# A decoder layer on one core: an opening in another order, and late projections split on GpSimd

## The diff under test

The loads that the cross-attention needs soon go from ScalarE's queue into SyncE's, behind the opening loads, and nine small ones of them into the late group. Nine bf16 matmuls on a tile of ones run ahead of the first projection. The eight early projections run in a row, each in a bank of its own, then the first four value projections in banks 4 and 5. ScalarE issues the stores of the first part of the first four jobs. The last two inputs are loaded after the first stacks have landed, and the parts have five buffers in place of four. For the eight late jobs ScalarE copies the raw projection to SBUF, and GpSimd splits it there, in place of VectorE. The reload of a stack waits for a unit's last scores in place of its last products. Two small constants of the expert stage are made on VectorE in the last units, in place of the opening.

```diff
-        QK_BANK = [(4, 5, 0, 1)[n % 4] if n < EARLY_JOBS else 7 for n in range(QK_JOBS)]
+        QK_BANK = [(4, 5, 0, 1, 2, 3, 6, 7)[n] if n < EARLY_JOBS else 7 for n in range(QK_JOBS)]
-        V_BANK = [6 + m % 2 for m in range(V_JOBS)]
+        V_BANK = [4 + m % 2 if m < 4 else 6 + m % 2 for m in range(V_JOBS)]
...
+            load_weight(sp, 0)
+            load_input(sp, 0)
+            load_weight(sp, 1)
+            load_input(sp, 1)
+            load_weight(sp, 2)
+            sp.dma_start(ident[:, :], t["ident"]).then_inc(loaded["const_loaded"], 16)
+            soon = [(w_in[n][:, :, :], t[n].rearrange("(c p) n -> p c n", p=P)) for n in ("cwk", "cwv")]
...
+                for dst, src in soon:
+                    sp.dma_start(dst, src).then_inc(loaded["soon_loaded"], 16)
...
+                for part in range(0 if n >= 4 else 1, 3):
...
+                    elif n >= EARLY_JOBS:
+                        sp.wait_ge((late_mid, late_low)[part - 1], n - EARLY_JOBS + 1)
...
             load_group(0, 0)
-            load_input(2)
-            load_input(3)
             sp.wait_ge(stack_loaded[0], 16 * LOADS)
+            load_input(sp, 2)
+            load_input(sp, 3)
...
-                    sp.wait_ge(probs_used, u * STEPS + (STEPS + PR))
+                    sp.wait_ge(scores_ready, u * STEPS + STEPS)
                     load_group(it + 1, unit_slot(k))
...
-                    elif 4 <= n < EARLY_JOBS:
-                        pe.wait_ge(rest_done, n - 3)
...
+                    if m < 2:
+                        pe.wait_ge(rest_done, 1 + m)
...
-                    pe.wait_ge(rest_done, job_of(u - 1) + 1)
+                    pe.wait_ge(raw_done, job_of(u - 1) - EARLY_JOBS + 1)
...
-            for n in range(4):
+            pe.wait_ge(warm_set, 1)
+            for k in range(WARM):
+                pe.matmul(bank[3], ones16[:, :], ones16[:, :].rearrange("p (o q) -> p o q", o=1).to_broadcast([P, 4, P]), start=True, stop=True)
+            for n in range(EARLY_JOBS):
                 for c in range(C2):
                     project(n, c)
             for m in range(4):
-                for c in range(C2):
-                    project(4 + m, c)
                 project_v(m, range(4))
...
-                    if job is not None:
-                        split_rest(job)
...
-                        elif p == 2 and job is not None:
-                            split_mid(job)
-                        elif p == 3 and job is not None:
-                            split_low(job)
...
             for n in range(4):
                 high(n)
+                act.wait_ge(hi_done, n + 1)
+                store_part(act, n, 0)
+            for n in range(4, EARLY_JOBS):
+                high(n)
...
+            def keep_raw(n):
+                act.wait_ge(parts_done if n < EARLY_JOBS + 2 else late_low, n - 5 if n < EARLY_JOBS + 2 else n - EARLY_JOBS - 1)
+                act.activation(rest[:, n % 2, :], bank[QK_BANK[n]], ACT.Copy).then_inc(raw_done, 1)
...
                         high(job_of(u))
+                        keep_raw(job_of(u))
...
+            for n in range(EARLY_JOBS, QK_JOBS):
+                m, raw, three = n - EARLY_JOBS + 1, rest[:, n % 2, :], parts[:, n % PARTS, :, :]
+                pool.wait_ge(raw_done, m)
+                pool.tensor_tensor(raw, raw, three[:, 0, :], ALU.subtract).then_inc(late_rest, 1)
+                pool.wait_ge(late_rest, m)
+                pool.tensor_copy(three[:, 1, :], raw).then_inc(late_mid, 1)
+                pool.wait_ge(late_mid, m)
+                pool.tensor_tensor(three[:, 2, :], raw, three[:, 1, :], ALU.subtract).then_inc(late_low, 1)
```

More of the change, by code:

```diff
@@ L60 @@
 MASK_STEPS = 8
-SOON = 14
-LATE = 6
+SOON = 5
+LATE = 15
 LOADS = len(Q_BLOCKS) + len(K_BLOCKS)
@@ L70 @@
 XW = D + 2
-RING = 4
+RING, PARTS, WARM = 4, 5, 9
 LEAD = 6
@@ L166, in build @@
         qstack1, kstack1 = sb1("qstack1", [P, 2, GH, 512], BF16), sb1("kstack1", [P, GH, S], BF16)
-        parts = sb1("parts", [P, RING, 3, 512], BF16)
+        parts = sb1("parts", [P, PARTS, 3, 512], BF16)
         rest = sb1("rest", [P, 2, 512])
@@ L229, in build @@
         v_ready, v_done, v_zeroed = sem("v_ready"), sem("v_done"), sem("v_zeroed")
-        ones_set = sem("ones_set")
+        ones_set, warm_set = sem("ones_set"), sem("warm_set")
         stack_loaded = [sem(f"stack_loaded{i}") for i in range(2)]
@@ L234, in build @@
         neg_loaded = sem("neg_loaded")
+        raw_done, late_rest, late_mid, late_low = map(sem, ("raw_done", "late_rest", "late_mid", "late_low"))
         scores_ready, probs_ready, probs_used = map(sem, ("scores_ready", "probs_ready", "probs_used"))
@@ L296, in job_of, with store_part, load_input, load_weight @@
             return n if EARLY_JOBS <= n < QK_JOBS else None
-        V_BANK = [6 + m % 2 for m in range(V_JOBS)]
+        V_BANK = [4 + m % 2 if m < 4 else 6 + m % 2 for m in range(V_JOBS)]
         def unit_slot(k):
             return (k // 2) % 2
+        def store_part(eng, n, part):
+            g, w, half = JOBS[n]
+            b, name = g // 2, "qk"[w]
+            layout = {"q": "d (h j s) -> h j d s", "k": "d (j h s) -> h j d s"}[name]
+            kept = part if name == "q" else 2 - part
+            dst = scratch[name][b * 2 + half, kept, :, :].rearrange(layout, h=2, s=512)[g % 2]
+            eng.dma_start(dst, parts[:, n % PARTS, part, :]).then_inc(parts_stored[n % RING], 16)
+        def load_input(eng, g):
+            eng.dma_start(xT[:, :, g * 512:(g + 1) * 512],
+                          t["xT"].rearrange("(c p) n -> p c n", p=P)[:, :, g * 512:(g + 1) * 512]).then_inc(xT_loaded[g], 16)
+        def load_weight(eng, i):
+            n = ("wq", "wk", "wv")[i]
+            eng.dma_start(w_in[n][:, :, :], t[n + "T"].rearrange("(c p) n -> p c n", p=P)).then_inc(w_loaded[i], 16)
         def await_outputs(eng, h):
@@ L318, in _ @@
         def _(sp):
[L319 to L329, removed]
+            load_weight(sp, 0)
[5 more added lines that the diff above has]
+            soon = [(w_in[n][:, :, :], t[n].rearrange("(c p) n -> p c n", p=P)) for n in ("cwk", "cwv")]
+            soon += [(ctxT[:, :, :], t["ctxT"].rearrange("(c p) n -> p c n", p=P)), (cbk[:, :], t["cbk"].rearrange("(h p) -> p h", p=P)),
+                     (rows["cbv"][:, :], t["cbv"].rearrange("(o n) -> o n", o=1).to_broadcast([P, D]))]
+            assert len(soon) == SOON
+            with nc.allow_non_contiguous_dma(reason="small bias vectors go over the partitions"):
+                for dst, src in soon:
+                    sp.dma_start(dst, src).then_inc(loaded["soon_loaded"], 16)
             def load_late():
@@ L335, in load_late @@
                          (xres[:, :, :], t["x"].rearrange("(n p) d -> p n d", p=P))]
+                late += [(block8[:, :], t["block8"]), (iota[:, :], t["iota"]), (slots[:, :], t["slots"]),
+                         (cbq[:, :], t["cbq"].rearrange("(h p) -> p h", p=P)), (wg[:, :, :], t["wg"].rearrange("(c p) n -> p c n", p=P)),
+                         (bg[:, :], t["bg"].rearrange("(o n) -> o n", o=1).to_broadcast([P, NE]))]
+                late += [(rows[n][:, :], t[n].rearrange("(o n) -> o n", o=1).to_broadcast([P, D])) for n in ("cbo", "gamma", "beta")]
                 assert len(late) == LATE
@@ L341, in store_parts @@
             def store_parts(n):
[L342 to L345, removed]
+                if n >= RING:
+                    sp.wait_ge(parts_stored[n % RING], 48 * (n // RING))
+                for part in range(0 if n >= 4 else 1, 3):
                     if part == 0:
                         sp.wait_ge(hi_done, n + 1)
+                    elif n >= EARLY_JOBS:
+                        sp.wait_ge((late_mid, late_low)[part - 1], n - EARLY_JOBS + 1)
                     elif part == 1:
@@ L353, in store_parts @@
                         sp.wait_ge(parts_done, n - 3)
-                    kept = part if name == "q" else 2 - part
-                    dst = scratch[name][b * 2 + half, kept, :, :].rearrange(layout, h=2, s=512)[g % 2]
-                    sp.dma_start(dst, parts[:, n % RING, part, :]).then_inc(parts_stored[n % RING], 16)
+                    store_part(sp, n, part)
             def load_group(pair, slot):
@@ L705, in rank @@
                 if g == 0:
-                    pe.wait_ge(constants_done, 2)
+                    pe.wait_ge(constants_done, 1)
                 for i in range(4):
@@ L930, in split_rest @@
                     dve.wait_ge(low_done, min(n - 1, 4))
-                dve.tensor_tensor(rest[:, n % 2, :], bank[QK_BANK[n]], parts[:, n % RING, 0, :], ALU.subtract).then_inc(rest_done, 1)
+                dve.tensor_tensor(rest[:, n % 2, :], bank[QK_BANK[n]], parts[:, n % PARTS, 0, :], ALU.subtract).then_inc(rest_done, 1)
             def split_mid(n):
                 dve.wait_ge(rest_done, n + 1)
-                dve.tensor_copy(parts[:, n % RING, 1, :], rest[:, n % 2, :]).then_inc(mid_done, 1)
```

(29 more changed lines are left out.)

## What the kernel has to compute

```python
def _L0_attn_ref(x, Wq, Wk, Wv):
    N, S, D = x.shape              # 2, 1024, 256
    H, hd = 16, 16
    q = (x @ Wq.T).reshape(N, S, H, hd).transpose(0, 2, 1, 3)
    k = (x @ Wk.T).reshape(N, S, H, hd).transpose(0, 2, 1, 3)
    v = (x @ Wv.T).reshape(N, S, H, hd).transpose(0, 2, 1, 3)
    energy = jnp.einsum('nhqd,nhkd->nhqk', q, k)
    attn = jax.nn.softmax(energy / jnp.sqrt(jnp.float32(hd)), axis=3)
    out = jnp.einsum('nhql,nhld->nhqd', attn, v)
    return out.transpose(0, 2, 1, 3).reshape(N, S, D)

x = _layernorm(x + _L0_attn_ref(x, Wq, Wk, Wv))
x = _layernorm(x + cross_attention(x, ctx, mask, ...))
x = _layernorm(x + experts(x, ...))
```

## Where the time went without the edit

| | us |
|---|---|
| median of three runs | 840.7 |
| the profiled execution | 841.91 |
| its span | 840.1 |
| TensorE busy (matmuls) | 711.0 (85%) |
| VectorE busy | 622.3 (74%) |
| ScalarE busy | 487.1 (58%) |
| GpSimd busy | 271.8 (32%) |
| mean of a 128x512 exponential on ScalarE | 0.595 |
| mean of a row maximum on VectorE | 1.219 |

### Its profile

How to read it: one execution, slowest core, us unless ns; L and a number is a source line. 1 busy time by engine, 2 the same in 40 slices (tenths; PEclk the granted TensorE clock), 3 DMA queues, 4 the chain that set the end, 5 groups by cost and what they waited for, 6 DMA issues and landing times.

```text
span 840.1 us, 14957 instructions
## 1 busy us (share of the span) xinstructions
PE 711.0 (85%) x4794; PEld 332.3 (40%) x4824; DVE 622.3 (74%) x1078; ACT 487.1 (58%) x982; POOL 271.8 (32%) x241
## 2 busy tenths in 40 slices
PE   6689999999999989999998879888688888778800
PEld 3442222322222222222222245465377566567600
DVE  3497888877888788787876559999547455589755
ACT  2116677777777667777777744543436466457621
POOL 8000400000000189794002143545602654434411
PEclk9898999999999999999999998998779999899965
DMA  7756131040310589897000082000232333413121
GB/s 197 182 123 125 42 72 43 10 86 20 77 38 14 107 241 264 269 256 209 1 1 1 1 291 110 2 2 26 77 108 62 108 96 87 143 53 91 59 100 50
DMA packets 51171, 80.75 MB, mean 96 GB/s; under 512 B 16468, under 2 KB 35415, under 8 KB 49689
## 3 DMA queue, kind: packets, MB, share of 16 engines
q1 hardware_dynamic: 37065, 44.91, 19.9%
q0 software_dynamic: 9952, 31.29, 12.2%
q10 hardware_dynamic: 4080, 3.61, 1.7%
HBM read 48.21 MB, written 33.11 MB: 97 GB/s over the span
## 4 chain that ended last, share of the span: by engine, by line
PE 56%; DVE 23%; DMA 6%; issue 6%; ACT 5%; SPq 2%; POOL 1%; another core or an unknown queue 1%; DVEq 1%; ACTq 0%; POOLq 0%
PE bank L544 12%; PE bank L536 12%; PE quad L517 11%; PE quad L870 6%; DVE rowmax L961 5%; PE bank L887 4%; DMA kstack<-k_parts 3%; PE bank L468 2%; DVE sc L1068 2%; DVE hl L1184 2%; DVE max L1064 2%; ACT probs L1486 2%; DVE sum L1076 1%; DMA qstack<-q_parts 1%
## 5 line engine op out<-in xcount | busy, mean ns | idle before, releaser
L961 DVE TENSOR_REDUCE rowmax<-quad 128x1 f32<-128x1024 f32 x256 | 303.0, 1219 | 75.8 <-PE quad L517 75.1
L1486 ACT ACTIVATE probs<-bank 128x512 f32<-128x512 f32 x512 | 284.0, 595 | 113.6 <-PE bank L536 110.9
L536 PE MATMUL bank<-qstack,kstack 98*128 98x512 bf16 x512 | 193.4, 386 | 11.2 <-ACT probs L1486 9.5
L517 PE MATMUL quad<-kstack,qstack 96*128 96x512 bf16 x512 | 177.8, 387 | 15.7 <-DVE rowmax L961 6.7
L870 PE MATMUL quad<-xbT,w 128*128 128x128 bf16 x1104 | 121.7, 224 | 29.1 <-DVE hl L1184 16.8
L544 PE MATMUL bank<-probs,v_all 128*32 128x512 f32 x1024 | 138.2, 608 | 0.0
L536 PEld LDWEIGHTS bank<-qstack,kstack 98*128 98x128 bf16 x512 | 48.8, 97 | 190.2 <-ACT probs L1486 163.4
L870 PEld LDWEIGHTS quad<-xbT,w 128*128 x1104 | 91.2, 100 | 58.5 <-issue 43.3
L1607 ACT ACTIVATE hid<-quad,b 128x128 f32<-128x128 f32 x184 | 52.5, 369 | 65.6 <-PE quad L870 41.7
L517 PEld LDWEIGHTS quad<-kstack,qstack 96*128 96x128 bf16 x512 | 48.5, 99 | 77.1 <-DVE rowmax L961 39.3
L1824 POOL DMA_INDIRECT y_tokens<-ysb,dest x46 | 49.0, 1066 | 82.3 <-DVE ysb L1198 75.6
(11 more groups left out here) (184 smaller groups left out, 928.3 us busy)
## 6 DMA issues: line engine op xcount, KB each, us to landing
xb<-x_sorted SPq DMA_DIRECT2D x46, 129.0 KB
x_sorted<-blank POOLq DMA_DIRECT2D x6, 774.0 KB, 9.0
w1raw<-in_w POOLq DMA_DIRECT2D x8, 512.0 KB, 6.2
w2raw<-in_w POOLq DMA_DIRECT2D x8, 512.0 KB, 6.5
w_split<-w1two POOLq DMA_DIRECT2D x8, 512.0 KB, 5.7
w_split<-w2two POOLq DMA_DIRECT2D x8, 512.0 KB, 4.1
w<-w_split SPq DMA_DIRECT2D x16, 256.0 KB, 5.6
w<-w_split SPq DMA_DIRECT2D x4, 1024.0 KB, 11.7
```

The lines of the kernel that those rows point to most:

```text
L517: mm = pe.matmul(bank[2 * (p % 2) + e], q, kstack[slot][0:MAXROW, j, e * 512:e * 512 + 512], start=True, stop=True)
L536: mm = pe.matmul(bank[4 + i % 2], kstack[slot][0:KROWS, j, kt * P:kt * P + P], qstack[slot][0:KROWS, half, j, :], start=True, stop=True)
L961: dve.tensor_reduce(rowmax[:, k % 2, p:p + 1], quad[:, 2 * (p % 2):2 * (p % 2) + 2, :].rearrange("p a n -> p (a n)"), AX_X, ALU.max).then_ ...
L1486: act.activation(probs[:, i % PR, :], bank[4 + i % 2], ACT.Exp, scale=INV4).then_inc(probs_ready, 1)
```

## Measured

The edit hardly moved the run time (-0.35%).

With the change the kernel takes 839.27 us, the median of 20 runs (836.54 to 841.38), against 841.71 of the kernel before (20 runs, 836.79 to 845.88). The ratio is 0.9965, 95% interval 0.9952 to 0.9979: 2.9 us faster by this ratio (the two medians lie 2.4 us apart), and within 1%. The span of its profiled execution is 838.2 us, and that execution took 840.08.

A forecast was written before the change was run, and what follows sets the result against it. The prediction took a row of waits to bound the kernel up to the first scores and TensorE after that. Its terms summed as 840.7 - 6.4 - 2.0 - 1.5 + 1.5 = 832.3; it predicted 832 us, range 826 to 838.

The forecast's parts named there:

- First scores at about 30.5 instead of 36.95: 6.4 us saved.: Opening: the shortened chain of loads, projections, stores and reload brings the first scores to about 30.5 us, saving 6.4 us.
- First matmul near 5.8 us, with the later weights queued behind the input.: Opening: with later weights queued behind, the first matmul starts near 5.8 us instead of 7.17.
- Warm matmuls give the higher clock, four jobs in 6.9 us.: Opening projections: warm matmuls beforehand give the higher clock, so four jobs take 6.9 us instead of 9.5.
- The last store leaves near 17.2 us.: Opening stores: with ScalarE issuing four of twelve, the last leaves near 17.2 us instead of 21.03, down at 21.2.
- The reload takes about 8.1 us, since 1 MB of input no longer shares the queue.: Opening, stacks' reload: without 1 MB of input on its queue it takes about 8.1 us, like later ones, instead of 10.27.
- The terms of the attention: Later units: 2.0 us saved on VectorE's slowed split, 1.5 on earlier stack loads, 1.5 lost to ScalarE's extra copy.
- The last unit with a late projection: Last late job's unit: VectorE's slowed split of 2.28 us leaves the chain, saving 2.0 us.
- ScalarE's extra copy: Eight units with a late projection: a copy of about 0.6 us delays the next exponential by perhaps 0.2 each, losing 1.5.
- Stack loads issued earlier: Later stacks: loads issued a few steps earlier cut TensorE's waits, about 2.4 us of time; 1.5 us taken as saved.
- VectorE's relief buys nothing: After the first scores: TensorE sets the pace, units of 26.1 or 24.4 us, so most of VectorE's relief gains nothing.
- the forecast's two terms for the split: Late projections: 2.0 us saved as VectorE's slowed split goes, 1.5 us lost to ScalarE's extra copy.
- The forecast's way to no gain: Near 842 us if copy and splits stalled eight units over 0.9 us each and late inputs delayed value projections 4 us.

## Looking back

### Why the forecast of 832 us was wrong

**The main cause.** The change was forecast to bring the first scores 6.4 us forward; it brought the first row-maximum matmul 0.5 to 1.4 us forward (36.43 and 35.53 us against 36.95 and 36.97), and a part of it that the forecast did not price took 3.2 us back at once. That part is nine small loads, put ahead of the load of unit 1's row maxima in one queue. It made that load 5.1 us long instead of 1.7, with TensorE idle for the last 1.8 of them: the stretch from the first row-maximum matmul to the eviction of the first unit's products grew from 56.0 to 59.2 us. With the nine loads issued behind it the stretch was 55.2 us and the kernel took 0.9942 of the time of the kernel before; with the nine (and two small constants that need them) made late in the otherwise unchanged kernel before, the stretch was 58.4 us and the kernel 0.5% slower. The larger part of the miss, 5.0 to 5.9 us, lies in the opening itself: GpSimd's memsets and splits held the last store until 20.30 us, where 17.2 was forecast, and the reload of the stacks is over 2 us longer than forecast.

**The step that failed: "First scores at about 30.5 instead of 36.95: 6.4 us saved."** Term by term:

- *First matmul near 5.8 us, with the later weights queued behind the input.* It started at 7.06 and 6.39 us in two profiles, against 7.17 and 7.22 before. In two runs with other edits, neither to the opening loads, it started at 6.28 and 5.82: when the input lands varies by over a microsecond.
- *Warm matmuls give the higher clock, four jobs in 6.9 us.* In the two profiles the first eight matmuls took 5.40 and 5.47 us, not 3.45. In the first, the nine warm matmuls end at 4.73 us, TensorE idles 2.33 us, and the clock is granted at 0.50 soon after the projections begin; in the second it idles 1.39 us and the profile's granted clock reads 1.00. With 20 warm matmuls, which leave no gap, the first eight took 3.60 us. The same nine were enough in two other runs: with gaps of 1.28 us (the nine loads behind) and 0.83 (the memsets behind the splits) the eight took 3.70 and 3.85. What decides is not shown, as no run changed the gap alone. The granted clock also reads 1.00 over the slow first eight of the kernel before (6.01 us), so that they ran at the lower clock is an inference from their duration.
- *The last store leaves near 17.2 us.* It left at 20.30. The forecast followed TensorE and SyncE, and overlooked that GpSimd was nearly as late: its memsets of 7.07 us end at 12.0, its last early split at 19.98 us, against 19.85 before. With the memsets put behind the splits these ended at 17.20, and the first row-maximum matmul came at 34.04 us; 20 warm matmuls alone left the splits where they were (the last began at 18.83 us, against 18.82). With both edits the last store left at 17.16 us, where the forecast had it. The part of this step that held: with four of the twelve stores issued by ScalarE, the last store left 0.7 us earlier although the splits ended no earlier.
- *The reload takes about 8.1 us, since 1 MB of input no longer shares the queue.* 8.1 us is what one load takes from issue to landing; the reload is six loads. From its first issue to the first row-maximum matmul it took 11.84 and 11.55 us with the input queued behind it, 12.14 and 11.97 without, so the input was not in its way. The forecast had 9.3 (21.2 to 30.5), 2.3 to 2.8 us too few.

**The terms of the attention held in the traces.** The last unit with a late projection became 1.82 us shorter (2.0 forecast). ScalarE's extra copy costs 0.13 us in each such unit (26.24 us against 26.11), about 1.0 in eight (1.5 forecast). Stack loads issued earlier: the seven units without a projection fell by 2.2 us in the mean of two profiles each (1.5 forecast), and TensorE's waits for `kstack`, 4.7 and 8.5 us in two profiles of the kernel before, are gone. With GpSimd's split put alone into the kernel before 5.7 us of them stayed, with the nine late loads alone 7.1, so neither removed them. That the earlier issue did is argued from this; it was not run alone. That VectorE's relief buys nothing in the other units with a late projection held: with the split alone they took 26.24 us, 0.13 more. But that kernel was timed 5.3 us faster (0.9937, 0.9915 to 0.9959), more than the whole change, and the forecast's two terms for the split come to 0.5. The forecast's way to no gain, the copy and the splits stalling each such unit by 0.9 us and the late inputs costing 4, did not come: the copy cost 0.13, and from the first row-maximum matmul to the first row maxima in the chain it took 16.9 us, against 17.0 before. The loss came from the load lists, which it passed over.

**What stays open.** What made the kernel with the split alone 5.3 us faster: its one profile shows 0.9 us in the units with a late projection, and the stretch behind the attention at 351.8 us against 355.9 and 354.0. Of the measured 2.9 us some may come from behind the attention, where the kernel after was 1.9 us shorter in the mean of two profiles; the kernel before alone varies by that much. And the repair of the opening (memsets behind the splits and 20 warm matmuls), which brought the first row-maximum matmul 3 us forward in the trace, was not seen in the timed runs (0.9977, 0.9952 to 1.0001).

### What to carry to other kernels

Before a chain is shortened by taking time from the engine on it, find the engine that is next: here GpSimd finished its part within 0.15 us of the old time, with slow projections and with fast ones, because of a memset nobody needed yet. When small loads are moved "to later", look for the next load on the same queue that an engine will wait for, and put them behind it. And a landing time per load is not the length of a reload of six.

### What the runs showed of the hardware

A queue held up a 4 KB load by 3.4 us with the DMA engines busy only 0.16 to 0.17 of the time (88 to 92 us): the load landed at 92.07 us, 0.28 us after the last broadcast row ahead of it. The Trainium skill, DMA: Bandwidth & Descriptors, section "Queues, rings and completion order", says that each DMA engine consumes the descriptors of a queue's ring in order. The trace agrees: behind the nine the load took 5.11 us, ahead of them 1.7.

VectorE was slowed by GpSimd by about the length of an instruction. Its 128x512 cast took 0.43 us alone, and 2.37 us beside GpSimd's memset in the run with the memsets moved (the first memset ended at about 20.9 us, the cast at 21.21); its subtraction of 0.69 us took 3.45 beside a GpSimd addition of 2.37. The Trainium skill, SBUF — State Buffer, section "SBUF: two separate sides", states that a VectorE instruction in a two-port mode, or one with two inputs in SBUF against a GpSimd instruction that reads SBUF, shares a port pair with GpSimd, and that whichever starts first holds the pair for its whole instruction while the other blocks. The sizes agree: 3.45 is about 0.69 and 2.37 in a row, with 0.39 us over. The order does not: by the profile's starts the subtraction began 0.53 us before the addition (706.03 against 706.56) and ended 0.55 us after it.

The pace of the warm matmuls does not rise at the same time in every execution: the same 20 took 5.98 us in one profile, 6.99 and 7.17 in two others, which delayed the projections by about 1.0 us. The granted clock reads 1.00 throughout in all three.
